# Attention scores of a cross-attention and feed-forward kernel as fp32 matmuls of one head per row quarter

## The chip, the core and the metric

The kernel runs on one core of a Trainium2 chip. The time is the device time of one execution in microseconds (us). The core has five engines that run their own instruction streams and meet at semaphores: TensorE (PE in the profile, its weight loads PEld), VectorE (DVE), ScalarE (ACT), GpSimd (POOL) and SyncE (SP), which issues the DMAs here.

## What is computed

Layernorm, cross-attention over 128 masked keys with 16 heads of 32 columns, residual, layernorm, feed-forward of width 2048, residual. The input is 2 batches of 2048 tokens by 512 columns, all fp32.

```python
x = x + xattn(_layernorm(x), ctx, ctx, mask, ...)     # B, S, D, H = 2, 2048, 512, 16; 128 keys
    qh, kh, vh = heads(q, Wq, bq), heads(k, Wk, bk), heads(v, Wv, bv)       # y = x @ W.T + bias
    scores = jnp.einsum('bhqd,bhkd->bhqk', qh, kh) / math.sqrt(DK)          # DK = 32
    scores = jnp.where(mask == 0, jnp.float32(-1000000000.0), scores)
    weights = jax.nn.softmax(scores, axis=-1)
    out = jnp.einsum('bhqk,bhkd->bhqd', weights, vh) ... @ Wo.T + bo
x = x + ffn(_layernorm(x), W1, b1, W2, b2)            # relu(h @ W1 + b1) @ W2 + b2
```

## The kernel before

The 4096 tokens are cut into 8 blocks of 512 (four tiles of 128). Attention runs over the 8 blocks, which alternate between the two batches; then the feed-forward runs over the same 8 blocks. `all_pairs` writes the first two and the last two attention blocks out and loops over the rest.

An attention block has 16 slots, one for each softmax unit `u`. A unit is 128 tokens by 4 heads (a group of heads `c = u // 4`, a token tile `t = u % 4`), 512 scores per token. The life of a unit runs through four engines. PE makes its scores (`scores`, lines 452 to 454: three fp32r products of 512 columns, lo*hi, hi*lo and hi*hi, against a block-diagonal copy of k, `kbd_hi` and `kbd_lo`). DVE copies them under the mask (L860) and takes the negative maximum (L867); ACT does four exponentials with row sums (`exps`, L683); DVE inverts the sums (`invert`, L847); POOL scales (`scale`, L951); PE transposes (`turn`, L495) three slots after the scores (LAG = 3); ACT copies the result out as `pT` (L675). When a group's four units are out, PE multiplies by v (`p_v`, L508: four heads, each in its own column quarter of the array); ACT and DVE split the result into `oT_hi` and `oT_lo` (L693, L781).

Each engine walks the slots in order and executes its list strictly in that order. In slot `u` DVE does the masked copy of `u`, the inverse of `u - 1`, the maximum of `u`, then what is late from slot `u - 1` (`late`), then a `normalise` (L759) in some slots. Three more pieces of PE work are spread over the slots by the table `STEPS`, in chunks of three fp32r products: the q projection of this block (`q`) and the next (`q0`), the output projection of the previous block (`o`), and the transposes of the next block's normalised tokens (`x`, L467), which ACT and DVE split into `xT_hi` and `xT_lo` (L658, L765). These jobs rotate over three PSUM banks. `PV_SLOTS`, `STATS_SLOTS`, `APPLY_SLOTS`, `BIAS_SLOTS` place the rest.

Ahead of the first block stand the loads, the layernorm of its tokens, the split of Wq and the first k products; k and v of both batches are made inside the first block (`k_product` L535, `v_product` L521). POOL also splits the feed-forward weights into fp32r pairs (`make_weights`, L961 and L965, four parts per chunk of 128 hidden columns), six parts in the last attention block and the others after it. In the feed-forward PE does 24 products of 512 columns per chunk.

Of the kernel before, what the change touches and what calls it, by code (L numbers as in the profile page):

```python
# [76 lines left out]
STATS_SLOTS = {0: 0, 1: 1, 2: 2, 3: 3}  # L77
RSTD_SLOT = 5
APPLY_SLOTS = {6: 0, 7: 1, 8: 2, 9: 3}
BIAS_SLOTS = {1: 0, 4: 1, 7: 2, 8: 3}  # L80

K_SLOTS = {2: 3}
K_OUT_SLOTS = {0: 2, 2: 3}
KBD_HI_SLOTS = {1: 2, 3: 3}
KBD_LOW_SLOTS = {0: 1, 4: 2, 8: 3}
V_SLOTS = {5: 0, 9: 1}
WO_SLOTS = {6 + n: n for n in range(2 * KC)}
N_PRO = TILES + 1


class Block:
# [24 lines left out]
    def jobs(self, slot=None):  # L116

        out, j, h = [], 0, 0
        for s, kind, which in JOBS:
            if self.has(kind):  # L120
                if slot is None or s == slot:

                    job = N_PRO + j if self.first else self.at(len(JOBS), N_PRO - TILES + j)
                    out.append((kind, which, job, self.at(len(JOBS) - TILES, N_PRO + h),
                                (N_PRO + j - (0 if self.first else TILES)) % 3))
                j += 1
                h += kind != "o"
        return out
# [4 lines left out]
    def bank(self, kind, which=0):  # L133

        return next(x[4] for x in self.jobs() if x[:2] == (kind, which))
# [18 lines left out]
FFN_JOB = O_LAST + TILES  # L154
FFN_HI = N_PRO + (len(JOBS) - TILES) * NB - 1

# [7 lines left out]
def build(nc, x, ctxT, mask, wqT, bq, wkT, bk, wvT, bv, woT, bo, w1, b1, w2, b2, x2_dram, out):  # L164
    ctx = ExitStack()
    with ctx:
# [31 lines left out]
        xT_hi = sb("xT_hi", [P, KC, BLOCK], F32R)  # L198
        xT_lo = sb("xT_lo", [P, KC, BLOCK], F32R)
# [27 lines left out]
        chunk_bytes = 4 * D * 4  # L227
# [10 lines left out]
        k_raw = sb("k_raw", [P, GROUPS, B, KEYS], at=oT_at + 4 * GROUPS * BLOCK + 4 * KC * B * KEYS)  # L238
# [5 lines left out]
        S_BANK, T_BANK, PV_BANK, JOB_BANK = bank[0:2], bank[2:4], bank[4], bank[5:8]  # L244
        K_BANK = bank[0:3] + [PV_BANK]
# [18 lines left out]
        job_done = sem("job_done")  # L264
        up_done = sem("up_done")
# [3 lines left out]
        kbd_first_hi = sem("kbd_first_hi")  # L269
        exped = sem("exped")  # L270
        pT_ready = sem("pT_ready")
        job_hi = sem("job_hi")
# [4 lines left out]
        kbd_ready = sem("kbd_ready")  # L277
# [5 lines left out]
        job_out = sem("job_out")  # L283
        oT_ready = sem("oT_ready")
# [12 lines left out]
        kbd_hi_done = sem("kbd_hi_done")  # L297
# [45 lines left out]
        def _(sp):  # L343
# [10 lines left out]
            for t in range(TILES):  # L354
                sp.wait_ge(job_done, t + 1)
# [12 lines left out]
            def attention(blk):  # L368
# [718 lines left out]
```

## Time and profile before

| | us |
|---|---|
| median of 3 runs (lowest, highest) | 1134.42 (1134.33, 1135.5) |
| span of the profiled execution | 1131.3 |
| first scores of the first block | 23.57 |
| attention blocks 2 to 7, each | 47.84 to 49.22 |
| last attention block, to the first feed-forward product | 43.63 |
| feed-forward, its second block to the end | 623.63 |
| busy: PE, DVE, ACT, POOL | 1113.0, 567.2, 430.9, 343.1 |

The span is from the first to the last instruction of one execution. The median of the runs is 3.1 us more than the span. A matmul's record is longer than the time until the next one may start, so PE's rate is read from start to start.

### The profile page before, as it was taken

The numbers are of one execution on the slowest core, as the hardware profiler recorded it, in microseconds if no ns is written. First come the engines' busy times: TensorE is split into PE (matmuls) and PEld (weight loads), VectorE is DVE, ScalarE is ACT, GpSimd is POOL, SyncE is SP. The second block draws the span as 40 slices with busy tenths as digits, with TensorE's granted clock in tenths as the row PEclk, the third lists the DMA queues.
The fourth block names the chain that finished last, engine by engine and source line by source line (L and its number), as shares of the span: only waits on it lengthen the run. The fifth ranks groups of instructions, "written<-read, shape, count | busy, mean of one in ns | idle before, by whom it ended". The sixth has DMA issues, their size and how long they took to land.

```text
span 1131.3 us, 16504 instructions
## 1 busy us (share of the span) xinstructions
PE 1113.0 (98%) x5348; PEld 891.2 (79%) x5348; DVE 567.2 (50%) x1048; ACT 430.9 (38%) x1415; POOL 343.1 (30%) x354
## 2 busy tenths in 40 slices
PE   8999999999999999999999999999999999999998
PEld 7667777777777778888888888888888888888887
DVE  6988888787887843343234224224224224224222
ACT  3798888788788841111111111111111111111110
POOL 5665545455464679912002002002002001000100
PEclk9999999999999999999999999999999999999999
DMA  9012121221214235211002003003003003001000
GB/s 325 12 37 75 55 96 53 90 74 47 84 48 140 94 98 182 75 49 63 1 19 93 0 0 111 0 0 111 0 0 111 0 0 111 0 0 62 14 1 37
DMA packets 46184, 67.00 MB, mean 59 GB/s; under 512 B 4272, under 2 KB 17072, under 8 KB 46128
## 3 DMA queue, kind: packets, MB, share of 16 engines
q1 hardware_dynamic: 45696, 66.34, 17.5%
q8 instruction: 23, 0.38, 0.1%
q14 instruction: 33, 0.27, 0.1%
q10 hardware_dynamic: 432, 0.01, 0.0%
HBM read 49.56 MB, written 16.78 MB: 59 GB/s over the span
## 4 chain that ended last, share of the span: by engine, by line
PE 78%; issue 7%; POOL 6%; DVE 5%; ACT 3%; DMA 0%; POOLq 0%; DVEq 0%; ACTq 0%
PE bank L452 24%; PE bank L454 24%; PE bank L453 24%; POOL pr L951 4%; ACT pr L683 2%; PE bank L495 2%; PE bank L467 2%; PE bank L508 1%; POOL res L942 1%; DVE neg_max L867 1%; DVE sc L860 1%; DVE xn L759 1%; POOL sc L945 0%; DVE stats L749 0%; ACT pT L675 0%
## 5 line engine op out<-in xcount | busy, mean ns | idle before, releaser
L733 ACT ACTIVATE h_raw<-bank,b_col 128x512 f32<-128x512 f32 x128 | 88.3, 691 | 592.7 <-PE bank L454 592.7
L886 DVE CAST h_hi<-h_raw 128x512 fp32r<-128x512 f32 x128 | 63.8, 499 | 456.3 <-ACT h_raw L733 456.3
L683 ACT ACTIVATE pr<-sc,neg_max 128x128 f32<-128x128 f32 x512 | 200.7, 399 | 49.9 <-DVE neg_max L867 49.9
L452 PE MATMUL bank<-w_chunk,h_lo 128*128 128x512 f32 x512 | 200.5, 392 | 0.0
L454 PE MATMUL bank<-w_chunk,h_hi 128*128 128x512 f32 x512 | 199.4, 389 | 0.0
L452 PE MATMUL bank<-xT_hi,w_chunk 128*128 128x512 f32 x512 | 199.4, 389 | 0.0
L454 PE MATMUL bank<-xT_hi,w_chunk 128*128 128x512 f32 x512 | 199.2, 389 | 0.0
L453 PE MATMUL bank<-w_chunk,h_hi 128*128 128x512 f32 x512 | 199.2, 389 | 0.0
L453 PE MATMUL bank<-xT_lo,w_chunk 128*128 128x512 f32 x512 | 199.2, 389 | 0.0
L951 POOL TENSOR_TENSOR pr<-pr,row_inv 128x512 f32<-128x512 f32 x128 | 133.4, 1042 | 174.6 <-DVE row_inv L847 174.3
L942 POOL TENSOR_TENSOR res<-res,b_row 128x512 f32<-128x512 f32 x32 | 45.5, 1453 | 403.8 <-DMA res<-x_between 403.7
L860 DVE COPY_PREDICATED sc<-mask_sb,bank 128x512 f32<-128x512 int32 x128 | 95.5, 746 | 46.6 <-PE bank L454 40.4
L454 PEld LDWEIGHTS bank<-w_chunk,h_hi 128*128 128x128 f32 x512 | 96.1, 188 | 20.1
L454 PEld LDWEIGHTS bank<-xT_hi,w_chunk 128*128 128x128 f32 x512 | 96.1, 188 | 19.9
L452 PEld LDWEIGHTS bank<-xT_hi,w_chunk 128*128 128x128 f32 x512 | 96.1, 188 | 19.9
L453 PEld LDWEIGHTS bank<-xT_lo,w_chunk 128*128 128x128 f32 x512 | 96.1, 188 | 19.9
L453 PEld LDWEIGHTS bank<-w_chunk,h_hi 128*128 128x128 f32 x512 | 96.2, 188 | 19.6
L452 PEld LDWEIGHTS bank<-w_chunk,h_lo 128*128 128x128 f32 x512 | 96.1, 188 | 19.5
L890 DVE TENSOR_TENSOR h_lo<-h_raw,h_hi 128x512 fp32r<-128x512 f32 x128 | 101.2, 790 | 3.4
L683 ACT ACTIVATION_READ_ACCUMULATOR pr<-sc,neg_max 128x1 f32 x512 | 100.4, 196 | 0.0
L867 DVE TENSOR_REDUCE neg_max<-sc 128x4 f32<-128x512 f32 x128 | 85.1, 665 | 0.0
L675 ACT ACTIVATE pT<-bank 128x512 f32<-128x512 f32 x128 | 75.6, 592 | 10.5 <-PE bank L495 10.5
(70 smaller groups left out, 1490.4 us busy)
## 6 DMA issues: line engine op xcount, KB each, us to landing
xn<-in_x SPq DMA_DIRECT2D x32, 256.0 KB, 2.8
res<-in_x SPq DMA_DIRECT2D x32, 256.0 KB, 3.1
x_between<-res SPq DMA_DIRECT2D x32, 256.0 KB, 2.0
xn<-x_between SPq DMA_DIRECT2D x32, 256.0 KB, 2.7
w_stage<-in_w SPq DMA_DIRECT2D x32, 256.0 KB, 3.0
res<-x_between SPq DMA_DIRECT2D x32, 256.0 KB, 3.6
out<-res SPq DMA_DIRECT2D x32, 256.0 KB, 2.1
mask_sb<-in_mask SPq DMA_DIRECT2D x8, 256.0 KB, 3.2
```

The costliest lines, as they stand in the source:

```text
L452: pe.matmul(out_ap, a_lo, b_hi, start=start, stop=False)
L453: pe.matmul(out_ap, a_hi, b_lo, start=False, stop=False)
L454: return pe.matmul(out_ap, a_hi, b_hi, start=False, stop=stop)
L675: act.activation(pT[:, c % 2, :, t * P:(t + 1) * P], T_BANK[u % 2][:, :].rearrange("p (h j) -> p h j", j=P), ACT.Copy).then_inc(pT_ready, 1)
L683: last = act.activation(pr[:, t, j, :], sc[:, t, j, :], ACT.Exp, bias=neg_max[:, t, j:j + 1], accum_out=row_sum[:, t, j:j + 1])
L733: act.activation(h_raw[:, m % 2, :], UP_BANK[m % 2][:, :], ACT.Relu, bias=b1_col[:, m:m + 1]).then_inc(relued, 1)
L860: dve.copy_predicated(sc[:, t], mask_sb[:, blk.b, t, :].unsqueeze(1).to_broadcast([P, 4, KEYS]), S_BANK[u % 2][:, :].rearrange("p (h k) -> ...
L867: dve.tensor_reduce(neg_max[:, t, :], sc[:, t], AX.X, ALU.max, negate=True).then_inc(maxed, 1)
L886: dve.tensor_copy(h_hi[:, m % 2, :], h_raw[:, m % 2, :]).then_inc(hi_done, 1)
L890: dve.tensor_tensor(h_lo[:, m % 2, :], h_raw[:, m % 2, :], h_hi[:, m % 2, :].bitcast(F32), ALU.subtract).then_inc(h_ready, 1)
L942: pool.tensor_tensor(res[:, t, :], res[:, t, :], row[:], ALU.add).then_inc(biased, 1)
L951: pool.tensor_tensor(pr[:, t], pr[:, t], row_inv[:, t, :].unsqueeze(2).to_broadcast([P, 4, KEYS]), ALU.mult).then_inc(scaled, 1)
```

## The change

The scores become plain fp32 matmuls. q stays one fp32 tile `qT` and k one tile `kT`, and head `j` of a group lies in partitions 32j to 32j + 31. For each token tile the four heads are multiplied one after the other, each from its own row quarter into its own PSUM bank (`S_BANK[j]`): 16 matmuls of 32 rows, 128 tokens and 128 keys for each group, at the group's first slot. The split of q, the block-diagonal k, its memsets and its fills go.

A softmax unit is now one head by 512 tokens, with the same number of elements and the same chain of operations. The scores of a group's four units come at once, so DVE copies two units in the group's first slot and one in each of the next two (`COPIES`). Banks: four for scores, two (`RING_BANK`) that turns, p_v products and x transposes take in turn (`RING`), two for jobs. PE's `p_v` and ACT's `oT_out` move from the end to the start of their slot, DVE's `oT_low` to the end of the same slot. `xT` exists twice, once for each parity of the block, and x transposes stand in slots 6 to 9. The k products of groups 2 and 3 move into slot 0 of the first block, the v products into its slots 1 and 2. The space freed holds two weight chunks, and POOL makes 14 parts in the last attention block.

```diff
 STEPS = {
...
+    0: [("q", 1, 0, 2)], 1: [("q", 1, 2, 4), ("q", 2, 0, 1)], 2: [("q", 2, 1, 4)], 3: [("o", 0, 0, 1)],
+    4: [("o", 0, 1, 2)], 5: [("o", 0, 2, 4), ("q", 3, 0, 1)], 6: [("q", 3, 1, 3)], 7: [("q", 3, 3, 4)],
+    8: [("o", 1, 0, 1)], 9: [("o", 1, 1, 3)], 10: [("o", 1, 3, 4), ("o", 2, 0, 2)], 11: [("o", 2, 2, 3)],
+    12: [("o", 2, 3, 4)], 13: [("q0", 0, 0, 3)], 14: [("q0", 0, 3, 4), ("o", 3, 0, 2)], 15: [("o", 3, 2, 4)],
 }
+X_SLOTS = {6: 0, 7: 1, 8: 2, 9: 3}
...
 PV_SLOTS = {3: 3, 7: 0, 11: 1, 15: 2}
+STATS_SLOTS = {1: (0,), 2: (1,), 3: (2, 3)}
+RSTD_SLOT = 4
+APPLY_SLOTS = {5: (0,), 6: (1,), 7: (2, 3)}
+BIAS_SLOTS = {1: 0, 3: 1, 6: 2, 9: 3}
+COPIES = {0: (0, 1), 1: (2,), 2: (3,), 3: ()}
+V_SLOTS = {1: 0, 2: 1}
+W_SLOTS = {u: u - 2 for u in range(2, UNITS)}
+FREE_CHUNKS = 2
...
+RING = []
+for slot in range(UNITS):
+    if slot in PV_SLOTS:
+        RING.append(("pv", PV_SLOTS[slot] - (GROUPS if PV_SLOTS[slot] == GROUPS - 1 else 0)))
+    RING.append(("turn", slot - LAG))
+    if slot in X_SLOTS:
+        RING.append(("x", X_SLOTS[slot]))
...
-        S_BANK, T_BANK, PV_BANK, JOB_BANK = bank[0:2], bank[2:4], bank[4], bank[5:8]
+        S_BANK, RING_BANK, JOB_BANK = bank[0:4], bank[4:6], bank[6:8]
...
+            def ring(blk, kind, which):
+
+                n = RING.index((kind, which))
+                before, back = RING[n - 2], 0 if n >= 2 else 1
+                if before[0] == "turn":
+                    wait(pe, pT_ready, blk.at(UNITS, before[1] + 1 - back * UNITS))
+                elif before[0] == "pv":
+                    wait(pe, oT_ready, blk.at(GROUPS, before[1] + 1 - back * GROUPS))
+                else:
+                    wait(pe, x_out, blk.x_no(before[1]) + 1 - back * TILES)
+                return RING_BANK[n % 2]
+
+            def scores(blk, c):
+                wait(pe, masked, blk.at(UNITS, TILES * c))
+                pe.wait_ge(job_out, blk.q_ready(c))
+                for t in range(TILES):
+                    for j in range(4):
+                        own = slice(j * DK, (j + 1) * DK)
+                        last = pe.matmul(S_BANK[j][:, t * KEYS:(t + 1) * KEYS], qT[own, c % 2, t * P:(t + 1) * P],
+                                         kT[own, c, blk.batch, :], start=True, stop=True)
+                        if t == TILES - 1:
+                            last.then_inc(scored, 1)
...
+            def q_out(job, src, c, units):
+                dve.wait_ge(job_done, job + 1)
+                wait(dve, scored, units)
+                dve.tensor_scalar(qT[:, c % 2, :], src[:, :], bq_col[:, c:c + 1], None, ALU.add).then_inc(job_out, 1)
...
             def attention(blk):
                 for u in range(UNITS):
...
+                    c, j = divmod(u, 4)
+                    for ahead in COPIES[j]:
+                        copy(blk, 4 * c + ahead)
...
-            pool.memset(kbd_lo[:].bitcast(F32), 0.0).then_inc(made, 1)
```

The order on PE around the second x transpose of a looped block shows the new waits. Before (`xT_hi, wq_lo` and its like are q chunks, `ident,xn` is the x transpose, `kbd,qT` the scores, `ident,pr` a turn):

```order
L454 MATMUL bank<-xT_hi,wq_hi 128x512
L161 REGISTER_ALU
L461 REGISTER_ALU [waits job_out]
L467 MATMUL bank<-ident,xn 128x128 [waits normed]
L467 MATMUL bank<-ident,xn 128x128 x3
L161 REGISTER_ALU
L452 MATMUL bank<-kbd_hi,qT_lo 128x512 [waits masked]
L453 MATMUL bank<-kbd_lo,qT_hi 128x512
L454 MATMUL bank<-kbd_hi,qT_hi 128x512
L495 MATMUL bank<-ident,pr 128x128 [waits pT_ready,scaled]
```

PE in slots 6 to 8 of a looped block in the changed kernel, from the first x transpose to the scores of group 2 (`pT,v_sb` is p_v, `kT,qT` the scores):

```order
L483 MATMUL bank<-ident,xn 128x128 x3
L525 MATMUL bank<-pT,v_sb 32x512 [waits pT_ready]
L525 MATMUL bank<-pT,v_sb 32x512 x3
L513 REGISTER_ALU [waits x_out]
L515 MATMUL bank<-ident,pr 128x128 [waits scaled]
L515 MATMUL bank<-ident,pr 128x128 x3
L455 MATMUL bank<-xT_hi_65,wq_lo 128x512
L456 MATMUL bank<-xT_lo_66,wq_hi 128x512
L457 MATMUL bank<-xT_hi_65,wq_hi 128x512
L170 REGISTER_ALU
L480 REGISTER_ALU [waits oT_ready]
L483 MATMUL bank<-ident,xn 128x128 [waits normed]
L483 MATMUL bank<-ident,xn 128x128 x3
L170 REGISTER_ALU
L504 MATMUL bank<-kT,qT 128x128 [waits job_out,masked]
L504 MATMUL bank<-kT,qT 128x128 x15
```

The turn now waits for `x_out` (DVE's split of the first x tile) and the second x transpose for `oT_ready` (DVE's `oT_lo`), and the scores of the next group stand behind both.

DVE in an x slot before (copy, inverse, maximum, then one split):

```order
L860 COPY_PREDICATED sc<-mask_sb,bank 128x512 [waits scored,exped]
L847 RECIPROCAL row_inv<-row_sum 128x4 [waits scaled,exped]
L867 TENSOR_REDUCE neg_max<-sc 128x4 [waits masked]
L763 REGISTER_ALU
L765 TENSOR_TENSOR xT_lo<-bank,xT_hi 128x4x128 [waits job_hi]
```

DVE from slot 7 into slot 8 in the changed kernel:

```order
L841 RECIPROCAL row_inv<-row_sum 128x4 [waits scaled,exped]
L866 TENSOR_REDUCE neg_max<-sc 128x4 [waits masked]
L767 TENSOR_TENSOR xT_lo_74<-bank,xT_hi_73 128x4x128 [waits x_hi_done]
L761 TENSOR_SCALAR xn<-xn,mean_var,rstd 128x512 [waits rstd_ready] x2
L784 TENSOR_TENSOR oT_lo<-bank,oT_hi 128x512 [waits oT_hi_done]
L846 REGISTER_ALU
L853 COPY_PREDICATED sc<-mask_sb,bank 128x512 [waits scored,exped] x2
L841 RECIPROCAL row_inv<-row_sum 128x4 [waits scaled,exped]
```

Four operations and two copies now stand between one maximum and the next inverse, where there were one or two and one copy.

## Rows read from the trace of the kernel before

**Rows 1.** The page: busy time, share of the span, instructions.
```profile
PE 1113.0 (98%) x5348; PEld 891.2 (79%) x5348; DVE 567.2 (50%) x1048; ACT 430.9 (38%) x1415; POOL 343.1 (30%) x354
```
**Rows 2.** Stretches by block: length, busy PE, PEld, DVE, ACT, POOL, clock, DMA.
```profile
23.57:69.65 46.08, 43.08 (x214) 29.68 (x213) 40.67 (x83) 34.68 (x139) 27.88 (x34) 1.00 0.16 51
69.65:117.83 48.18, 47.28 (x260) 35.41 (x256) 39.64 (x78) 41.46 (x162) 25.11 (x28) 1.00 0.16 56
...
310.65:358.49 47.84, 47.09 (x261) 35.51 (x257) 39.27 (x77) 40.35 (x156) 24.71 (x27) 1.00 0.22 73
358.49:402.12 43.63, 42.07 (x240) 31.42 (x237) 38.03 (x74) 38.40 (x152) 27.71 (x29) 1.00 0.32 103
```
**Rows 3.** Timeline of PE: start, length, line, operands; a turn, nine products, p_v.
```profile
208.84 0.60 PE L495 MATMUL bank<-ident,pr 128*128 128x128 f32 x4
209.19 0.48 PE L452 MATMUL bank<-wo_hi,oT_lo 128*128 128x512 f32 x1
...
209.98 0.39 PE L452 MATMUL bank<-wo_hi,oT_lo 128*128 128x512 f32 x1
...
212.03 0.60 PE L495 MATMUL bank<-ident,pr 128*128 128x128 f32 x4
212.56 1.06 PE L508 MATMUL bank<-pT,v_sb 128*32 128x512 f32 x8
213.56 0.50 PE L452 MATMUL bank<-kbd_hi,qT_lo 128*128 128x512 f32 x1
```
**Rows 4.** Timeline of PE: fp32 products of 256 and of 512 columns, full array.
```profile
21.70 1.89 PE L535 MATMUL bank<-ctx_raw,wk_raw 128*128 128x256 f32 x8
...
36.67 3.60 PE L521 MATMUL bank<-wv_raw,ctx_raw 128*128 128x512 f32 x8
```
**Rows 5.** Timeline: a weight load beside a running product.
```profile
208.61 0.39 PE L454 MATMUL bank<-kbd_hi,qT_hi 128*128 128x512 f32 x1
208.61 0.37 PEld L495 LDWEIGHTS bank<-ident,pr 128*128 128x128 f32 x2
```
**Rows 6.** Timeline of ACT and DVE: from one unit's exponentials to the next unit's.
```profile
234.09 0.41 ACT L683 ACTIVATE pr<-sc,neg_max 128x128 f32<-128x128 f32 x1 [0.34 <-DVE neg_max L867]
...
235.56 0.19 ACT L683 ACTIVATION_READ_ACCUMULATOR pr<-sc,neg_max 128x1 f32 x1
235.65 0.58 ACT L675 ACTIVATE pT<-bank 128x512 f32<-128x512 f32 x1
235.78 0.18 DVE L847 RECIPROCAL row_inv<-row_sum 128x4 f32<-128x4 f32 x1 [0.24 <-ACT pr L683]
...
235.88 0.66 DVE L867 TENSOR_REDUCE neg_max<-sc 128x4 f32<-128x512 f32 x1
...
236.57 0.40 ACT L683 ACTIVATE pr<-sc,neg_max 128x128 f32<-128x128 f32 x1 [0.34 <-DVE neg_max L867]
```
**Rows 7.** Timeline of DVE: splits in a row, a masked copy, a normalise alone.
```profile
202.15 1.28 DVE L765 TENSOR_TENSOR xT_lo<-bank,xT_hi 128x512 fp32r<-128x512 f32 x2
203.34 0.68 DVE L781 TENSOR_TENSOR oT_lo<-bank,oT_hi 128x512 fp32r<-128x512 f32 x1
203.94 0.73 DVE L860 COPY_PREDICATED sc<-mask_sb,bank 128x512 f32<-128x512 int32 x1
...
243.87 0.54 DVE L759 TENSOR_SCALAR xn<-xn,mean_var,rstd 128x512 f32<-128x512 f32 x1
```
**Rows 8.** Timeline of POOL and DVE before the first block.
```profile
8.70 3.51 POOL L979 MEMSET kbd_lo<- 128x4096 f32 x1
8.87 4.99 DVE L759 TENSOR_SCALAR xn<-xn,mean_var,rstd 128x512 f32<-128x512 f32 x4 [1.52 <-POOL rstd L938]
13.46 0.87 POOL L929 TENSOR_SCALAR wq_hi<-wq_raw 128x512 fp32r<-128x512 f32 x1 [1.25 <-DMA wq_raw<-in_wqT]
```
**Rows 9.** Timeline of DVE: a normalise beside POOL's work.
```profile
237.04 1.56 DVE L759 TENSOR_SCALAR xn<-xn,mean_var,rstd 128x512 f32<-128x512 f32 x1
```
**Rows 10.** Groups by line: the low half of a weight part on POOL.
```profile
L965 POOL TENSOR_TENSOR w_chunk<-w_stage,w_chunk 128x512 fp32r<-128x512 f32 x32 | 44.1, 1378 | 2.4
```

More of the change, by code:

```diff
@@ L116, in jobs @@
     def jobs(self, slot=None):
-        out, j, h = [], 0, 0
+        out, j = [], 0
         for s, kind, which in JOBS:
@@ L133, in bank, with x_no @@
     def bank(self, kind, which=0):
-        return next(x[4] for x in self.jobs() if x[:2] == (kind, which))
+        return next(x[3] for x in self.jobs() if x[:2] == (kind, which))
+    def x_no(self, t):
+        return self.at(TILES, TILES + t)
     def q_ready(self, c):
@@ L489, in turn, with x_turn @@
-            def turn(blk, u):
-                t = u % TILES
-                pe.wait_ge(scaled, blk.at(UNITS, u + 1))
-                wait(pe, pT_ready, blk.at(UNITS, u - 1))
-                for j in range(4):
-                    last = pe.transpose(T_BANK[u % 2][:, j * P:(j + 1) * P], pr[:, t, j, :], ident[:, :])
-                last.then_inc(turned, 1)
-            def p_v(blk, c):
-                if blk.first:
-                    slot = next(u for u in PV_SLOTS if PV_SLOTS[u] == c)
-                    pe.wait_ge(v_ready, sum(u < slot for u in V_SLOTS))
-                pe.wait_ge(pT_ready, blk.at(UNITS, TILES * (c + 1)))
-                wait(pe, oT_ready, blk.at(GROUPS, c))
+            def x_turn(dst, t, ready):
+                pe.wait_ge(normed, ready)
+                for k in range(KC):
+                    w = slice(k * P, (k + 1) * P)
+                    last = pe.transpose(dst[:, w], xn[:, t, w], ident[:, :])
+                last.then_inc(x_done, 1)
@@ new lines, in turn, with p_v @@
+            def turn(blk, slot):
+                dst = ring(blk, "turn", slot - LAG)
+                of, u = blk.unit(slot - LAG)
+                pe.wait_ge(scaled, of.at(UNITS, u + 1))
+                for t in range(TILES):
+                    last = pe.transpose(dst[:, t * P:(t + 1) * P], pr[:, u % 4, t, :], ident[:, :])
+                last.then_inc(turned, 1)
+            def p_v(blk, c, late_by=0):
+                dst = ring(blk, "pv", c - late_by * GROUPS)
+                of = blk.prev() if late_by else blk
+                pe.wait_ge(pT_ready, of.at(UNITS, TILES * (c + 1)))
@@ L667, in pT_out, with x_hi @@
-            def pT_out(blk, u):
-                c, t = divmod(u, TILES)
-                act.wait_ge(turned, blk.at(UNITS, u + 1))
-                if t == 0:
-                    wait(act, pv_done, blk.at(GROUPS, c - 1))
-                    if blk.first and c == 0:
+            def x_hi(no, src, t, par):
+                act.wait_ge(x_done, no + 1)
+                act.activation(xT_hi[par][:, :, t * P:(t + 1) * P], src[:, :].rearrange("p (k j) -> p k j", j=P),
+                               ACT.Copy).then_inc(x_hi_done, 1)
@@ L674, in pT_out @@
+            def pT_out(blk, slot):
+                of, u = blk.unit(slot - LAG)
+                c, j = divmod(u, 4)
+                act.wait_ge(turned, of.at(UNITS, u + 1))
+                if j == 0:
+                    wait(act, pv_done, of.at(GROUPS, c - 1))
+                    if of.first and c == 0:
                         act.wait_ge(k_done, GROUPS)
-                act.activation(pT[:, c % 2, :, t * P:(t + 1) * P],
-                               T_BANK[u % 2][:, :].rearrange("p (h j) -> p h j", j=P), ACT.Copy).then_inc(pT_ready, 1)
+                act.activation(pT[:, c % 2, j, :], RING_BANK[RING.index(("turn", slot - LAG)) % 2][:, :],
+                               ACT.Copy).then_inc(pT_ready, 1)
```

379 lines of the change are left out of this document (156 added, 223 removed), and 6 rows, old and new, of the table STEPS.

## The prediction

> **What bounds the kernel now.** I read the page first: PE is busy for 1113.0 of 1131.3 us [rows 1]. Then the stretches by block: PE is busy for 47.1 to 47.3 of the 47.8 to 48.2 us of an attention block, at a granted clock of 1.00 (2.4 GHz), and DVE and ACT for about 40 each [rows 2]. So PE sets the end everywhere, in the feed-forward too, which the change doesn't touch. Last I read the timeline for PE's rate and for what would be next. Nine products of 512 columns go from 209.98 to 212.03, so 0.228 each; a turn takes 0.35 to the next product's start; p_v takes 1.0 and, with what it costs the work on both sides (0.53 from the turn to it, where 0.35 is a turn's own), 1.2 [rows 3].
>
> What would be next is a loop of ACT and DVE. The exponentials of a unit start at 234.09 and their last record ends at 235.75; then come the inverse at 235.78, the maximum from 235.88 to 236.54 and the next exponentials at 236.57: 2.48 us [rows 6]. DVE takes the inverse of u - 1 ahead of the maximum of u, so two units never overlap here. Sixteen units need at least 39.7 us, and more in each slot in which DVE has over 1.8 us of other work between a maximum and the next inverse.
>
> **The scores on PE.** Removed are 12 products of 0.228 for each group, 2.74, so 10.9 a block. Added are 16 fp32 matmuls. An fp32 matmul shows as two records of two passes each: eight records of 256 columns go from 21.70 in 1.89, those of 512 columns eight in 3.6 [rows 4], that is 0.22 and 0.43 each. At 128 columns a record needs 0.11 of array time, and a weight load of 128 columns as much, since a turn of four loads takes 0.35 to 0.44 [rows 3]. There are 32 such pairs, in rounds of four quarters. No row shows row quarters. The nearest is p_v, four column quarters: its eight records of 0.43 would take 3.4 one by one, and took 1.06 [rows 3]. I take side by side for row quarters too: 8 rounds of 0.11 and 0.3 for the first load and the drain, 1.2 a group, from the start of the scores to DVE's copy. The bounds are 1.0 (no drain) and 3.8 (all 32 one after the other). In between, 2.0, lies the case that a quarter's next load waits for its own running product: 8 rounds of 0.22. In this trace a load starts at 208.61 beside the product that starts then [rows 5], which speaks against it.
>
> The Trainium skill ("TensorE: Matmul & The Clock Gate", "What overlaps and what doesn't") says that a weight load overlaps a running matmul only when the row group differs. By that rule the scores take 2.0; it is rival 2 below. The trace differs for the full array, where loads and products of the same rows overlap.
>
> With 1.2, PE's work in a block is 47.85 - 10.9 + 4.8 = 41.7, with no wait. If that were all, the gain would be 6 us a block.
>
> **DVE, ACT, POOL.** ACT loses four q_hi a block; DVE's q_out takes the place of q_lo at about the same cost. Copy, inverse, maximum, exponentials and scale have the elements they had. The loop of 2.48 stays. What changes is where DVE's other work lies. A split or a sum costs 0.6 in a row of them (two take 1.28 where one takes 0.68), a copy 0.65 likewise, a normalise 0.45 to 0.54 alone [rows 7] and up to 1.56 beside POOL [rows 9].
>
> **The hand-overs.** I follow one looped block from maximum to maximum (R0 is the end of slot 0's). PE starts turn u - 3 in slot u, and ACT's exponentials in slot u stand behind the copy-out of that turn.
> - R0 to R4: slots 0 to 2 take 2.5 each. Slot 3 has q_out 0.6, oT_lo 0.6, two means 0.2, two copies 1.3, inverse and maximum 0.67: 3.4. Together 10.9.
> - R4 to R8: three slots of 2.48. Then, after maximum 7: DVE splits x tile 0 (0.6), and only then may PE turn unit 4, since the two ring banks are taken; PE adds one chunk (1.1). DVE goes on with two normalises (0.9) and oT_lo (0.6, with its tail 0.7), and x tile 1 waits for that: 2.2 after maximum 7. Then x 1 (0.44), the scores of group 2 (1.2), two copies (1.3), inverse and maximum (0.75): 5.8. Together 13.2.
> - R8 to R12: PE's chain. q_out and x_lo(1) by 1.25, x 2 0.44, slot 9 with two chunks and x 3 2.25, slot 10 with three chunks 2.5, p_v 1.2, slot 11 1.1, scores 1.2, copies 1.3, 0.75: 12.0, against 10.7 of DVE's own.
> - R12 to the next R0: three slots of 2.48. q_out of q0 stands after maximum 15 (0.6); then the scores of the next block (1.2), copies, maximum (2.05): 3.9. Together 11.3.
>
> Sum 47.4. Slots 5 and 6 have a normalise that can run beside POOL's scale, for which I add 0.2: **47.6 a block**, where the six looped and neighbouring blocks before took (358.49 - 69.65)/6 = 48.1 [rows 2]. PE's 6 us are waited away again: the scores stand on the path at three of four groups, and each starts after a hand-over from DVE.
>
> **The first block.** The normalises ahead of it took 4.99 beside the 3.51 memset [rows 8]; alone they take 2.2. The q product then waits for POOL's split of Wq, which lands at 13.46 [rows 8] and takes 4, so it starts near 17.5; its 12 products, q_out and no k product ahead of the scores give their start at 21.2 instead of 23.57: -2.4. But slots 0 to 2 now hold both k products (3.6), both v products (7.0, eight records in 3.6 each [rows 4]) and eight q chunks (5.5). With the scores, a v copy and a turn the next group starts 18.6 after the first, where it is 10.3 in a looped block. ACT and DVE have no work then, and with their loop at its limit they don't catch up: +8.3. Without o chunks R8 to R12 falls back to 10.5: -1.5. The block takes 47.4 + 8.3 - 1.5 = 54.2 instead of 46.1 [rows 2]. Net +5.7.
>
> **The last block** has no q0, but the first feed-forward product stands behind p_v of group 2, which needs the copy-out that ACT does after exponentials 13: R0 + 38.6 + 1.7 + 0.6, p_v 1.2, two turns 0.9, and 3.2 from the scores to R0 make 46.2 instead of 43.6 [rows 2]. POOL makes 14 parts there, up to 1.38 each [rows 10], beside the normalises and scales: 1.5 more. So +4.1. In the feed-forward POOL starts 8 parts further on and stays ahead; if that cover were gone, PE would wait at the chunks, at most 1.4 for a part. The loads of the next tokens are issued by SP when an x transpose is done, as before, and are read ten slots later.
>
> Sum: +5.7 - 6 * 0.54 + 4.1 = **+6.6** on 1131.3, so 1137.9; the median lies 3.1 above the span, 1141.
>
> **Rivals.**
> 1. The hand-overs are hidden, and only DVE's own lists count: 10.9 + 11.5 + 10.7 + 10.6 = 43.7 a block. Six blocks give -26.6, the first +3.5, the last 0: 1111. For it: PE has 6 us of slack a block to run ahead with, DVE waited for PE rather than the reverse, and it decides if PE gets the second x transpose out before DVE comes to oT_lo. Against it: the ring has two banks, and the order on PE puts the scores behind both waits. This is the faster side.
> 2. A quarter's load waits for its product: scores 2.0, +0.8 on three groups and 0.3 on the fourth, 2.7 a block, +21: 1162.
> 3. The quarters don't run side by side at all, so that the change doesn't do what it says: scores 3.8, 2.6 on three groups and 2.1 on the fourth, +9.9 a block: 1220. p_v speaks against it.
>
> **Chances.** My forecast has 0.50, spread from 1125 to 1152 by what each hand-over may be off (0.2 at each of eight in a block is 13 us): of it 0.08 is faster, 0.07 within 0.2% (2.3 us, about what a measurement of this kernel can tell from no change), 0.35 slower. Rival 1 has 0.27, rival 2 0.15, rival 3 0.08. Faster 0.35, same 0.07, slower 0.58. The range leaves out rival 3 and the tail of rival 1: 1106 to 1168.
>
> **What would show it.** In the timeline of PE, four records of the scores starting within some 0.03 and the next four 0.11 later, 1.2 from the first to DVE's copy; if 0.22 or 0.11 for each record alone, rivals 2 or 3. In the waits, PE on x_lo and oT_lo of DVE, DVE's copy on the scores, together some 6 us a block; if PE waits for nothing, rival 1. By block: near 54 for the first, 47.6 for the looped ones. I am wrong if the looped blocks take under 46 or over 50, or if the granted clock leaves 1.00 while PE waits.

## The result, and the profile after

The changed kernel takes 1179.9 us (median, 1177.6 to 1182.1) where the kernel before takes 1134.6 (1134.3 to 1135.5): a ratio of 1.040, 95% interval 1.038 to 1.041. I had said 1141, at most 1168. The sign was right and the size was not. The profiled execution has a span of 1180.2 us; it is the slowest of the four (1182.1), so the splits below add up to 2 us more than the median's would.

The busy time on the page, against [rows 1], and the share of TensorE's clock that was granted in 40 slices of the span:

```profile
PE 1099.3 (93%) x5988; PEld 870.7 (74%) x5988; DVE 550.1 (47%) x1032; ACT 415.1 (35%) x1379; POOL 329.9 (28%) x340
PEclk9969999899998988999999999999999999999999
```

The stretches by block answer to [rows 2]: length, busy PE, PEld, DVE, ACT and POOL, granted clock, DMA share and GB/s. The last row is all of the feed-forward.

```profile
23.89:84.03 60.14, 45.91 (x301) 30.33 (x301) 36.72 (x74) 34.91 (x140) 25.35 (x28) 0.82 0.14 41
84.03:137.95 53.92, 47.59 (x336) 34.77 (x336) 37.14 (x76) 39.28 (x156) 24.56 (x27) 0.88 0.15 50
137.95:188.57 50.62, 42.97 (x336) 31.13 (x336) 37.80 (x77) 38.23 (x153) 24.64 (x27) 0.97 0.22 69
188.57:240.32 51.75, 44.78 (x336) 32.47 (x336) 37.86 (x77) 38.44 (x153) 24.62 (x27) 0.93 0.21 67
...
394.11:450.05 55.94, 42.33 (x316) 29.63 (x317) 38.50 (x76) 38.68 (x153) 33.79 (x35) 0.86 0.30 92
450.05:1180.20 730.15, 726.05 (x3262) 601.08 (x3260) 237.19 (x407) 105.78 (x166) 114.54 (x104) 1.00 0.13 43
```

The whole loss lies in attention. The feed-forward takes 730.2, and took 729.2. Every attention block has a clock under 1.00, and all of them had 1.00 before. Against the 1137.9 that my sum gave, the excess of 42.3 splits into +2.7 before the first scores (23.9, not 21.2), +5.9 in the first block (60.1, not 54.2), +24.5 in the six blocks from 84.03 to 394.11 (310.1, not 285.6), +8.2 in the last (55.9, not 47.7) and +1.0 behind it.

TensorE's timeline through slots 6 to 8 of the looped block from 188.57 answers to [rows 3]: start, length, line, operands, count, and in brackets the idle time before and what ended it.

```profile
206.64 0.60 PE L483 MATMUL bank<-ident,xn 128*128 128x128 f32 x4
207.71 1.07 PE L525 MATMUL bank<-pT,v_sb 128*32 128x512 f32 x8 [0.47 <-ACT pT L683]
211.31 0.65 PE L515 MATMUL bank<-ident,pr 128*128 128x128 f32 x4 [2.54 <-DVE xT_lo L767]
211.72 0.47 PE L455 MATMUL bank<-xT_hi,wq_lo 128*128 128x512 f32 x1
...
212.82 0.93 PE L483 MATMUL bank<-ident,xn 128*128 128x128 f32 x4 [0.17 <-DVE oT_lo L784]
213.69 2.09 PE L504 MATMUL bank<-kT,qT 32*128 32x128 f32 x32
215.71 1.01 PE L515 MATMUL bank<-ident,pr 128*128 128x128 f32 x4
...
219.44 0.73 PE L483 MATMUL bank<-ident,xn 128*128 128x128 f32 x4 [2.02 <-DVE xT_lo L767]
219.97 1.06 PE L515 MATMUL bank<-ident,pr 128*128 128x128 f32 x4
```

The two waits stand where I had put them: turn 4 on VectorE's x_lo of tile 0, and tile 2's transposes on x_lo of tile 1. What I hadn't put into the sum is what follows. From 213.1 to 216.5 and from 219.9 to 223.3 the granted clock is 0.5, 1.2 GHz. The transposes take 0.93 where they take 0.60, and the 32 records of the scores 2.09 where another group takes 1.17:

```profile
188.57 1.17 PE L504 MATMUL bank<-kT,qT 32*128 32x128 f32 x32 [0.33 <-DVE qT L773]
```

VectorE's timeline behind that group, from its q_out to the maximum:

```profile
187.78 0.74 DVE L773 TENSOR_SCALAR qT<-bank,bq_col 128x512 f32<-128x512 f32 x1
188.44 0.68 DVE L784 TENSOR_TENSOR oT_lo<-bank,oT_hi 128x512 fp32r<-128x512 f32 x1
190.04 1.37 DVE L853 COPY_PREDICATED sc<-mask_sb,bank 128x512 f32<-128x512 int32 x2 [0.93 <-PE bank L504]
191.31 0.16 DVE L841 RECIPROCAL row_inv<-row_sum 128x4 f32<-128x4 f32 x1
191.39 0.65 DVE L866 TENSOR_REDUCE neg_max<-sc 128x4 f32<-128x512 f32 x1
```

The records of a group come in eight rounds of four, 7 ns apart within a round and 0.112 between rounds (0.21 behind the first), and the next instruction starts 1.10 after the first record. So the quarters do run side by side. The copy starts after 1.47, where I had 1.2.

### The profile page after: what moved, and what is told of

Same layout as the page of the kernel before. It is cut to its first block, busy times and chain, and to the rows that moved or that the text cites. A ratio compares the mean times of both kernels' runs of the same rounds, so it can differ in the third digit from the quotient of the medians.

```text
span 1180.2 us, 17570 instructions
## 1 busy us (share of the span) xinstructions
PE 1099.3 (93%) x5988; PEld 870.7 (74%) x5988; DVE 550.1 (47%) x1032; ACT 415.1 (35%) x1379; POOL 329.9 (28%) x340
## 4 chain that ended last, share of the span: by engine, by line
PE 75%; DVE 11%; ACT 6%; issue 5%; DMA 1%; POOL 1%; DVEq 1%; SPq 0%; ACTq 0%
PE bank L455 22%; PE bank L456 22%; PE bank L457 22%; ACT pr L691 6%; PE bank L504 4%; DVE neg_max L866 3%; PE bank L483 3%; PE bank L515 2%; DVE xn L761 2%; DVE qT L773 1%; DVE xT_lo L767 1%; PE bank L525 1%; DVE sc L853 1%; DVE row_inv L841 1%; DVE stats L751 1%
## 5 line engine op out<-in xcount | busy, mean ns | idle before, releaser
L941 POOL TENSOR_TENSOR res<-res,b_row 128x512 f32<-128x512 f32 x32 | 45.4, 1450 | 409.9 <-DMA res<-x_between 409.9
L515 PEld LDWEIGHTS bank<-ident,pr 128*128 128x128 f32 x512 | 63.6, 151 | 71.7 <-POOL pr L950 23.5
L515 PE MATMUL bank<-ident,pr 128*128 128x128 f32 x512 | 87.8, 299 | 29.5 <-DVE xT_lo L767 19.9
L853 DVE COPY_PREDICATED sc<-mask_sb,bank 128x512 f32<-128x512 int32 x128 | 90.9, 737 | 51.2 <-PE bank L504 51.1
L691 ACT ACTIVATION_READ_ACCUMULATOR pr<-sc,neg_max 128x1 f32 x512 | 96.5, 188 | 0.0
```

What stands on the lines that cost most here:

```text
L515: last = pe.transpose(dst[:, t * P:(t + 1) * P], pr[:, u % 4, t, :], ident[:, :])
L691: last = act.activation(pr[:, j, t, :], sc[:, j, t, :], ACT.Exp, bias=neg_max[:, j, t:t + 1], accum_out=row_sum[:, j, t:t + 1])
L853: dve.copy_predicated(sc[:, j], mask_sb[:, blk.b], S_BANK[j][:, :].rearrange("p (t k) -> p t k", k=KEYS)).then_inc(masked, 1)
L941: pool.tensor_tensor(res[:, t, :], res[:, t, :], row[:], ALU.add).then_inc(biased, 1)
```

## Experiments

Theory A: the hand-overs hold the block, and each of TensorE's waits costs again by the clock behind it. Its rivals: the narrow products lower the clock by themselves (B); the clock is a by-product off the path (C); VectorE's list in slot 7 holds the block wherever the scores stand (D). Later ones are named where they came up. In the timelines of the experiments the line numbers are a few higher; the operands tell the step.

`fill_idle(n, bank)` is a new function of n identity transposes. The last `if` of e2 stands behind slot 15. Ratios are to the kernel before, on the same chip. "A looped block" in the text and tables is the mean of the second to the seventh block (51.7 in the changed kernel), and "Rn to Rm" is the time between the ends of the maxima of units n and m.

**Is it the clock? Fill the waits (e1).**

```diff
+ if u == 7:
+     pe.wait_ge(masked, blk.at(UNITS, 5))
+     fill_idle(20, S_BANK[0])
  if not (blk.first and u < LAG):
      turn(blk, u)
...
+ if u == 8:
+     pe.wait_ge(masked, blk.at(UNITS, 9))
+     fill_idle(16, S_BANK[0])
  x_turn(ring(blk, "x", t), t, blk.x_no(t) + 1)
...
+ fill_idle(24, S_BANK[3])
  pe.wait_ge(wq_ready, KC // 2)
```

> The changed kernel with TensorE kept busy where it waited: 20 extra identity transposes into score bank 0 (free there) ahead of turn 4's wait in slot 7, 16 more ahead of the x transposes of slot 8, 24 more ahead of the first q product, all thrown away. Nothing else moves. Theory A (the wait costs twice: once as a wait, and once because the granted clock falls to 0.5 behind it, so that the scores of group 2 take 2.09 us instead of 1.17 and the turns and products around them double): the granted clock stays near 1.00, R4 to R8 (the time between the row maxima of unit 4 and of unit 8) falls from 15.2 to about 13.7, R8 to R12 from about 14 to 12.5, a looped block from 51.7 to about 49, the time from 1180 to about 1160. Rival C (only the waits cost, the clock is a by-product off the path): a looped block stays at 51.7 and the time at 1180. Rival B (the narrow products of 32 rows lower the clock by themselves): the half-clock stretches stay where they are, and so does the time.

1165.3 us, ratio 1.025 (1.022 to 1.028): 14.6 us come back from work that is thrown away. TensorE's timeline in slot 7, and one looped block:

```profile
151.77 2.40 PE L481 MATMUL bank<-ident 128*128 128x128 f32 x20
154.32 0.66 PE L520 MATMUL bank<-ident,pr 128*128 128x128 f32 x4
...
156.49 1.17 PE L509 MATMUL bank<-kT,qT 32*128 32x128 f32 x32
```

```profile
131.13:180.62 49.49, 45.75 (x373) 33.86 (x373) 37.89 (x77) 38.26 (x153) 24.69 (x27) 1.00 0.22 70
```

R4 to R8 falls from 15.15 to 14.0, R8 to R12 from 14.0 or 12.5 (with or without a second stretch at half clock) to 12.5. Theory A holds, and rivals B and C fall: the scores are the same, turn 4 starts as late behind its p_v as before (3.55, where the changed kernel has 3.60), and only the clock differs. 14.6 is a third of the excess and too low a price for the clock: in the profiled execution of e1 one R12 to R0 takes 17.4 and not 11.7, by a stall told in the last section. Without it, the six blocks from the second to the seventh would give back 14 us of their 24.5, and the whole some 20 of 42.3. Half clock is left in the first and the last block of e1, so 20 is a lower bound. But the clock isn't the whole: the looped blocks of e1 take 49.1 and not 47.6.

**What a group of scores costs (e3, e4).** e3 computes each group twice over in place, e4 turns the order of its loops:

```diff
- for t in range(TILES):
-     for j in range(4):
+ for j in range(4):
+     for t in range(TILES):
```

> The changed kernel with each group of scores computed twice over in place (64 records instead of 32, the second pass writes the same numbers). If the four row quarters run side by side throughout, a group takes 2.3 us instead of 1.17 and each hand-over gets 1.1 us longer: 4.4 us a looped block, about 1215 for the whole. If the added work of TensorE by itself kept its clock up (theory: the clock goes by how busy TensorE is, not by what follows a wait), part of that comes back: group 2 would run at full clock, a looped block would get about 3 us back, and the time would be near 1190. Theory A: the wait of 2.5 us ahead of turn 4 is still there, the clock still falls behind it, group 2 takes 4.2 us, and the time is 1215 or a little more.

> The changed kernel with the 16 score products of a group in another order: the four token tiles of one head (one row quarter, one bank) first, then those of the next head, so that neighbours share their quarter. If the quarters run side by side only because neighbours lie in different quarters, a group takes 3.5 to 3.8 us (32 x 0.11) instead of 1.17, each hand-over gets 2.4 us longer, a looped block about 61 and the time about 1255. If TensorE's queue lets a later quarter overtake, it stays at 1.17 and 1180.

e3: 1206.5 us, 8.5 under the 1215 that I expected, ratio 1.063 (1.061 to 1.065), mean clock 0.968. e4: 1239.3, ratio 1.092 (1.090 to 1.094). A group at full clock in e3, and in e4 with the turn behind it:

```profile
153.40 2.07 PE L505 MATMUL bank<-kT,qT 32*128 32x128 f32 x64
```

```profile
206.86 2.82 PE L504 MATMUL bank<-kT,qT 32*128 32x128 f32 x32 [0.33 <-DVE qT L773]
209.61 0.66 PE L515 MATMUL bank<-ident,pr 128*128 128x128 f32 x4
```

Thirty-two more records add 0.90, eight rounds of 0.112, and 26.6 us in all, 3.3 a block: the scores do stand on the path, at three of four groups in full (R12 to R0 grows by 0.9) and at the fourth in part (R0 to R4 by 0.6). More work in the same place doesn't keep the clock up. In e4 the same 32 records take 2.75 to the turn, not 1.10; it lies below my 3.5, since a quarter's first records start while the one before it still has some to run. The concurrency of the change hangs on its loop order.

**Scores a slot earlier (e2).**

```diff
- if j == 0:
...
-     scores(blk, c)
+ if blk.first and u == 0:
+     scores(blk, 0)
+ if j == 3 and c < GROUPS - 1:
...
+     scores(blk, c + 1)
...
+ if not blk.last:
+     scores(blk.next(), 0)
```

> The changed kernel with the scores of a group issued one slot earlier on TensorE: at the end of the place where slot 3, 7 and 11 begin (ahead of their p_v product and turn) and at the end of slot 15 for the next block, instead of ahead of slot 4, 8, 12 and 0. The score banks are free there, since the last copy of a group is in slot 2 of the four. Theory A (the hand-over between groups, scores queued behind a turn that waits for VectorE's x_lo, is what holds a block, and the clock falls behind that wait): a looped block falls to 44 to 46.5 us, near the loop of VectorE and ScalarE (43.7), the granted clock is 0.97 or more, and the time is about 1180 - 6 x 6 - 8 = 1136, 1120 to 1150. Rival D (the transposed-x and oT_lo steps of VectorE in slot 7 hold TensorE whatever the place of the scores): the wait of 2.5 us at turn 4 stays and delays the next turns instead; a looped block stays at 50 to 52, the time at 1170 to 1185.

1149.9 us, ratio 1.012 (1.010 to 1.014). It gives 30 us back. A looped block takes 48.1, R4 to R8 12.05. The wait for x_lo is still 2.2 us, and nothing urgent stands behind it. Theory A is right in direction and D is wrong, but 48.1 is 1.6 above what A allowed.

**More of the hand-over moved (e5, e6, e7, e9, e10).** In e5 also the masked copies go one slot ahead, and all four groups' scores stand at the head of slots 3, 7, 11 and 15, with q0's steps in slots 12 and 13. e6 takes a normalise out of slot 7 and puts q3's steps, two now, ahead of turn 4. e7 adds e8's weights (below) and e1's transposes ahead of the first q product. e9 makes two changes at once: ScalarE's exponentials go ahead of its oT_hi and pT copies in slots 3, 7, 11 and 15, and TensorE's scores go behind p_v and turn, except in slot 7. e10 adds e11's edit (below). The lines here are two of e5's edits, one of e6's, and e9's on ScalarE.

```diff
- COPIES = {0: (0, 1), 1: (2,), 2: (3,), 3: ()}
+ COPIES = {0: (1,), 1: (2,), 2: (3,), 3: ()}
...
+ if j == 3 and not (blk.last and u == UNITS - 1):
+     copy(*((blk, u + 1) if u + 1 < UNITS else (blk.next(), 0)))
...
- APPLY_SLOTS = {5: (0,), 6: (1,), 7: (2, 3)}
+ APPLY_SLOTS = {5: (0,), 6: (1,), 7: (2,), 8: (3,)}
...
+ if u in PV_SLOTS:
+     exps(blk, u)
  if u in PV_SLOTS and blk.pv(u):
      oT_out(blk, u)
  if not (blk.first and u < LAG):
      pT_out(blk, u)
- exps(blk, u)
+ if u not in PV_SLOTS:
+     exps(blk, u)
```

> The changed kernel with the hand-over between groups taken apart on both sides: TensorE issues a group's scores at the head of slot 3, 7, 11 and 15 (the last for the next block, with the steps of q0 in slots 12 and 13 so that its q is there), and VectorE takes the masked copy of every unit one slot ahead, also the first of a group (it was two copies in the group's first slot, behind the scores). Theory A (the hand-overs are what a block loses above the loop of 2.48 us a slot): R0 to R4 and the others fall from 11.5 to 12.6 in the kernel with early scores to 10 to 11 each, a looped block to 42 to 45 us, the time to about 1149 - 7 x 3.7 = 1123, 1112 to 1132. Rival D (the wait at turn 4 for x_lo and the full slot 7 of VectorE hold the block): R4 to R8 stays at 12, a looped block at 46.5 to 48, the time at 1137 to 1150.

> The kernel of e5 with slot 7 relieved: the normalises of tokens 2 and 3 in slots 7 and 8 (both stood in 7), and TensorE's q3 steps of slot 7 (two of four now) ahead of turn 4, where it waited 2.2 to 2.5 us for x_lo. Theory A: that wait shrinks to under 1 us, no half-clock stretch is left in a looped block, R4 to R8 falls by 1 to 2 us against e5, the time by 8 to 14 us. Rival C: only the order of the wait changes, R4 to R8 and the time stay as in e5 within 3 us.

> The kernel of e6 with 11 weight parts in the last block, from slot 5 (behind the root of slot 4), instead of 14 from slot 2, and 24 transposes that are thrown away ahead of the first q product. Theory A: the last block loses its wait for the root and its half-clock stretches, 4 to 8 us; the first scores come at 22.8 instead of 23.9; the weights that are made later cost less than 2 us at the start of the feed-forward. Against e6 -4 to -8 us. If the parts taken out of the last block are wanted at once by the feed-forward, the gain is given back there: within 2 us of e6.

> The kernel of e7 with another order in slots 3, 7, 11 and 15: ScalarE takes the four exponentials of the slot ahead of its oT_hi and pT copies (it took them behind), and TensorE issues the next group's scores behind p_v and turn (not in slot 7). In e5 to e7 the maxima of unit 3, 7, 11 and 15 were followed by their exponentials only 1.5 to 2.5 us later, since ScalarE stood at the pT copy of a turn that had not been done. Theory E (that is the whole of what was left of a hand-over once the scores and copies were early): R0 to R4 falls from 11.5 to about 10.1, R4 to R8 from 12.7 to 10.7, R8 to R12 from 12.5 to 10.5, a looped block from 48.2 to 42.5 to 44.5, the time from 1158 to about 1125. Rival F (TensorE itself is the bound by then, 42 to 43 us of work in a block and waits of its own for the ring banks): a looped block 46 to 48, the time 1145 to 1158.

> The kernel of e9 with the row maxima of a slot ahead of the reciprocals of the slot before on VectorE, so that maxima, exponentials and reciprocals are no longer one chain of 2.48 us a slot. Theory E: a looped block is then bound by TensorE's own 42 to 43 us, and falls 0 to 1.5 us below e9; the time 1112 to 1126. Rival F: no change against e9 within 3 us, since TensorE's waits for the ring banks set the pace.

| run | us | ratio (95%) | looped block |
|---|---|---|---|
| e5 | 1156.5 | 1.019 (1.018 to 1.021) | 48.9 |
| e6 | 1165.2 | 1.025 (1.022 to 1.028) | 48.8 |
| e7 | 1158.5 | 1.020 (1.017 to 1.023) | 49.0 |
| e9 | 1164.3 | 1.025 (1.022 to 1.028) | 50.1 |
| e10 | 1146.5 | 1.010 (1.009 to 1.012) | 47.9 |

Four of the five expectations missed. e7 lies 6.7 below e6, as expected (4 to 8), though only 3 of it are in the last block (54.1 in e6, 51.2 in e7). In all five, one block of the six has 1.8 to 3.1 more in its R12 to R0, at the turn of the hardware loop (last section), so 0.3 to 0.5 of each mean isn't the edit's: without it, e5's are within 0.5 of e2's. e6's looped blocks from 114 us on have no half clock left, e5's have one such stretch each, and R4 to R8 is 12.7 in both: with nothing urgent behind it, the half clock cost nothing here.

Three engines' timeline in e5, around the exponentials of unit 3, shows why the copies bought nothing:

```profile
188.26 1.17 PE L507 MATMUL bank<-kT,qT 32*128 32x128 f32 x32 [0.53 <-DVE qT L778]
189.36 1.07 PE L528 MATMUL bank<-pT,v_sb 128*32 128x512 f32 x8
190.36 0.66 PE L518 MATMUL bank<-ident,pr 128*128 128x128 f32 x4
190.49 0.60 ACT L710 ACTIVATE oT_hi<-bank 128x512 fp32r<-128x512 f32 x1 [1.33 <-PE bank L528]
191.05 0.60 ACT L688 ACTIVATE pT<-bank 128x512 f32<-128x512 f32 x1
191.55 0.39 ACT L696 ACTIVATE pr<-sc,neg_max 128x128 f32<-128x128 f32 x1
```

The scores wait for q_out, p_v and the turn stand behind them, ScalarE waits for both, and unit 3's exponentials start 1.5 after their maximum (190.04). The hand-over went from copies to exponentials. In e9 the exponentials start at once, and the wait moves on: oT_hi is late, so oT_lo is, and the second turn behind p_v has no ring bank. As e9 moved the scores too, its loss isn't shown to be the exponentials' alone. TensorE in e9:

```profile
194.56 0.65 PE L523 MATMUL bank<-ident,pr 128*128 128x128 f32 x4 [1.64 <-DVE oT_lo L806]
```

**The weights of the last block (e8).**

```diff
- W_SLOTS = {u: u - 2 for u in range(2, UNITS)}
+ W_SLOTS = {u: u - 5 for u in range(5, UNITS)}
```

> The changed kernel with only this moved: 11 weight parts in the last block, from slot 5, instead of 14 from slot 2. My working priced the parts at +1.5 us for the last block, which took 55.9 us where 46.2 + 1.5 were expected. If the parts ahead of the root cause most of that (root, normalise, x transposes late, clock down), the last block falls from 55.9 to 50 to 52 and the time from 1180 to about 1175. If the last block is long for the reasons of the others (waits at slot 7 and 8, clock), it stays at 54 to 56, and the time at 1179 to 1181.

1175.5 us, ratio 1.035 (1.033 to 1.037). `W_SLOTS` is now also shorter: 11 parts from slot 5, not 14 from slot 2. The last block, against 55.94:

```profile
394.32:445.76 51.44, 40.49 (x316) 28.47 (x317) 38.34 (x76) 38.11 (x151) 33.62 (x35) 0.90 0.33 101
```

It gives 4.4 us, all of it there: R4 to R8 falls from 19.05 to 16.21 and R8 to R12, where less of it is at half clock, from 13.7 to 12.4. In the changed kernel, POOL and VectorE in that block (slots 4 to 6) read:

```profile
411.33 0.62 POOL L960 TENSOR_SCALAR w_chunk<-w_stage 128x512 fp32r<-128x512 f32 x1
411.91 0.21 POOL L935 TENSOR_TENSOR rstd<-mean_var,eps 128x4 f32<-128x4 f32 x1
412.20 1.02 POOL L937 TENSOR_TENSOR rstd<-rstd,minus_half 128x4 f32<-128x4 f32 x1
413.25 1.26 DVE L761 TENSOR_SCALAR xn<-xn,mean_var,rstd 128x512 f32<-128x512 f32 x1 [2.42 <-POOL rstd L937]
```

The root stood behind halves of weight parts (this one, and two more since 406.24), and VectorE's whole list waited 2.42 us for it. In e8 VectorE doesn't wait for the root.

**The loop's floor (e11, e12, e13, e14).** My sums stand on 2.48 us a slot, [rows 6]. e11 breaks that chain alone. e12 is e2 and e11 together, e13 adds e6's two edits, e8's weights and e1's 24 transposes, and e14 is e11's edit on the kernel before.

```diff
- if not (blk.first and u == 0):
-     invert(*blk.unit(u - 1))
  dve.wait_ge(masked, blk.at(UNITS, u + 1))
  dve.tensor_reduce(neg_max[:, j, :], sc[:, j], AX.X, ALU.max, negate=True).then_inc(maxed, 1)
+ if not (blk.first and u == 0):
+     invert(*blk.unit(u - 1))
```

> The changed kernel with only this: the row maxima of a slot ahead of the reciprocals of the slot before on VectorE. It takes away the 2.48 us floor of a slot, on which all of my sums stood, and leaves the hand-overs. If the floor matters in the 12 slots that run at it, R0 to R4 and the others fall by 0.2 to 0.6 us a slot, a looped block from 51.7 to 46 to 49, the time to 1140 to 1160. If the scaling that follows the reciprocals (a slot's turn waits for it) is what is late, the turns get later by the time of the maxima, and the time is 1175 to 1195.

> The two edits that paid most, together on the changed kernel: scores issued one slot earlier on TensorE (e2, 1150 us) and the row maxima ahead of the reciprocals on VectorE (e11, 1155 us). Theory G (the lost time is made of two things that add: scores queued behind waiting turns, with the clock they cost, and the chain of 2.48 us through maxima, exponentials and reciprocals): R0 to R4 10.3 to 10.6, R4 to R8 11 to 12, R8 to R12 11.5 to 12.5, R12 to R0 10.9, a looped block 44 to 46.5, the time 1149 - 7 x 2.5 = 1131, 1120 to 1142: level with the kernel before or under it. Rival F (both edits take the same slack, and TensorE's waits for the ring banks set 47 to 48 us a block, as in e10): 1143 to 1150.

> The kernel of e12 with slot 7 relieved as in e6 (normalises of tokens 2 and 3 in slots 7 and 8, TensorE's q3 steps ahead of turn 4), 11 weight parts in the last block from slot 5 as in e8, and 24 transposes thrown away ahead of the first q product. Theory G: the last block loses 4 to 6 us as in e8, the half-clock stretches around slot 7 go, and the time is 5 to 9 us below e12. Rival F: under 4 us below e12.

> The kernel before, with only the row maxima of a slot ahead of the reciprocals of the slot before on VectorE (the edit of e11). The kernel before is bound by TensorE, which is busy for nearly all of a block of 48.1 us and shows a granted clock of 1.00. If that is what bounds it, maxima that come earlier change nothing, 1132 to 1137, and the gain of e12 and e13 is one that only the changed kernel can take. If the chain of 2.48 us also bounds part of the kernel before, it falls to 1110 to 1128, and the comparison of e13 with the kernel before is unfair to it.

| run | us | ratio (95%) | looped block | clock |
|---|---|---|---|---|
| e11 | 1154.8 | 1.019 (1.017 to 1.021) | 47.8 | 0.988 |
| e12 | 1130.7 | 0.997 (0.995 to 0.998) | 45.7 | 0.992 |
| e13 | 1127.1 | 0.992 (0.990 to 0.995) | 45.4 | 0.991 |
| e14 | 1135.0 | 1.000 (0.999 to 1.001) | 48.2 | 0.997 |

e11: TensorE in slot 7, and the block around it.

```profile
198.53 0.65 PE L515 MATMUL bank<-ident,pr 128*128 128x128 f32 x4 [2.53 <-DVE xT_lo L767]
```

```profile
176.65:224.34 47.69, 41.53 (x337) 29.79 (x336) 38.23 (x76) 37.93 (x154) 24.70 (x27) 1.00 0.22 73
```

The edit gives 25 us alone, from the floor and from the clock together: R12 to R0 falls from 11.7 to 10.7, R0 to R4 from 10.9 to 10.5, and R4 to R8 and R8 to R12 to 14.0 and 12.5, where e1 has them. So 1.4 of the 3.9 that a looped block loses are the floor's, and most of the rest is the clock's; why the clock stays up here isn't shown. 1.8 us more lie before the first scores, where the edit changes nothing. With the early scores the gains nearly add (49 of 55 us), theory G. A looped block and the last one in e13:

```profile
167.18:212.58 45.40, 41.41 (x337) 29.87 (x336) 37.91 (x76) 37.70 (x154) 24.67 (x26) 1.00 0.26 77
348.87:396.27 47.40, 38.42 (x318) 26.84 (x317) 38.25 (x75) 37.64 (x152) 33.22 (x35) 0.94 0.36 112
```

e13 is 0.8% faster than the kernel before. 3.6 us apart from e12, it is just under rival F's bound of 4, so its edits are worth less here than I thought: the last block falls from 48.8 to 47.4 and the looped ones by 0.4, and the first one, with two stretches at half clock, grows from 51.9 to 54.6. e14 is a control. The edit that is worth 25 us on the changed kernel is worth nothing (1.000) on the kernel before, whose TensorE is the bound. The other edits were not tried on it. But e13's six blocks from the second on are 16.7 us shorter than those of the kernel before, where TensorE's idle time adds up to 5.4, so new orders alone can't give that (the first and the last block lose 8.5 and 3.8 again). So the gain of e13 comes, in the main, from the smaller scores, once the orders on TensorE and VectorE let them be used: TensorE has 41.4 us of work in a block instead of the 47.1 of [rows 2], and still waits for 4.

## Why the prediction was wrong, point by point

**Scores.** Right in kind: quarters side by side, 8 rounds of 0.11. From start to copy I had 1.2 and it is 1.47, which adds 0.25 to each of the three groups on the path. Rival 3 fell (e4 shows what it would look like). Rival 2 fell too: a quarter's next load does not wait for its own running product, as the rounds are 0.112 apart and not 0.22. The rule of the Trainium skill ("TensorE: Matmul & The Clock Gate", "The mechanism", under "What overlaps and what doesn't"), that only another row group's load overlaps, would have made it 2.0 us a group; here the measurement decides against it.

**Hand-overs.** The mechanism was right, with its three places. Term by term, predicted, then measured in the changed kernel, then with the clock kept up (e1): R0 to R4 10.9, 10.9, 10.9; R4 to R8 13.2, 15.15, 14.0; R8 to R12 12.0, 12.5 or 14.0, 12.5; R12 to R0 11.3, 11.7, 11.7. Their sum was to be 47.4 and is 49.1 at full clock. The terms were too small by 0.4 to 0.8 at three of the four group changes, 10 us over six blocks; 0.25 of each is the latency above, and the rest wasn't traced.

**The clock: the step that failed.** I wrote each of TensorE's steps behind a wait at the rate of [rows 3], and set "if the granted clock leaves 1.00 while PE waits" only as a condition for being wrong. It left, and the sum had nothing for it. In looped blocks one or two stretches at half clock lie behind the waits of slots 7 and 8, on the path of group 2's scores, and cost 1.2 to 2.7 us a block, 14 us over six blocks. Filling the waits gave 14.6 us in all, and some 20 without the stall of e1. PE's 6 us of freed time were not only waited away, as I had said. They also slowed what was left.

**First block.** The second group of scores came 18.6 after the first, as worked out. The start was late by 2.7. POOL's split took longer, so that the q product began at 18.38 instead of 17.5, and behind its wait it ran at half clock:

```profile
18.38 0.66 PE L455 MATMUL bank<-xT_hi,wq_lo 128*128 128x512 f32 x1 [3.02 <-issue]
18.84 0.63 PE L456 MATMUL bank<-xT_lo,wq_hi 128*128 128x512 f32 x1
```

Products 0.43 apart instead of 0.228, for eight of twelve, are 1.6 of it. The fall is not bound to that wait: in e2 and e11, whose program is the same up to there, TensorE waited as long (3.08 and 3.04), kept the full clock, and the first scores came at 22.2 and 22.1. TensorE in e2:

```profile
18.25 0.47 PE L458 MATMUL bank<-xT_hi,wq_lo 128*128 128x512 f32 x1 [3.08 <-issue]
```

The rest of the block had the half clock from 56.0 to 73.1 and from 79.9: +5.9. In e1, with less half clock there, it takes 58.2, so the clock is part of that; how much the rest of my working missed isn't shown.

**Last block.** The working gave 1.5 to the weight parts. Moved behind the root and cut to 11, they take 4.5 less (e8), by the root that they delayed and the clock behind it. I had priced POOL's added work by what it does to its neighbours, not by what stands behind it in POOL's own order. The rest of the +8.2 is clock (0.86) and hand-overs, not taken apart. **Feed-forward:** untouched, as said.

**Rival 1, the faster side,** needs the orders changed. The changed kernel as written is nowhere near it. With e13's order a block takes 45.4, against its 43.7. What holds the last 4 us of TensorE's waits is open: in the block shown e13 has them on x_lo (1.4), oT_lo (1.4), q_out (0.6) and a normalise (0.5), and no run took them away one by one.

## What to carry to other kernels

Work taken off the bounding engine can be worth nothing until the orders of the engines that feed it are written anew: here the same edit was +4.0% as given and -0.8% with the orders on TensorE, VectorE and POOL changed. When you free TensorE, price each of its new waits twice, once as a wait and once for what runs behind it at half clock. And before you add a step to an idle engine, ask what stands behind it in that engine's list.

## What the runs showed of the hardware

- The granted clock falls to 1.2 GHz behind some waits and not behind others. In the changed kernel it fell behind a wait of 2.54 for x_lo; in e11 there is a wait of 2.53 at the same turn, another of 2.37 in the next slot, and the block shows 1.00. Before the first scores the same program kept the clock in one execution and lost it in another. What decides it was not tried.
- Neighbouring records in four row quarters run four at a time (1.10 us for 32), neighbours in one quarter mostly one at a time (2.75; 32 steps of 0.112 would be 3.6).
- In e1 TensorE stood twice in the middle of a group of scores, 2.28 and 2.29 us, with nothing to wait for that the profile shows, at the turn of the hardware loop between the fourth and the fifth block, and ran at half clock behind it. No such wait is there in the changed kernel, and it made that block's R12 to R0 17.4 us long. e1 has 72 instructions more in the loop, and its page lists 38 packets of instructions on queue 8 where the changed kernel's has 27, which would fit a load of code. But e3 has more added instructions in the loop and 42 such packets, and TensorE has no such stall in it, so the cause stays open. At the same turn VectorE stands for 2.4 to 2.9 us with nothing to wait for that the profile shows, in the kernel before and in e5, e6, e7, e9 and e10, not in the changed kernel. TensorE's timeline in e1, and the row of its page:

```profile
231.56 0.49 PE L509 MATMUL bank<-kT,qT 32*128 32x128 f32 x4 [2.28 <-issue]
234.34 2.08 PE L509 MATMUL bank<-kT,qT 32*128 32x128 f32 x28 [2.29 <-issue]
```

```profile
q8 instruction: 38, 0.62, 0.2%
```

The same row of the changed kernel, and of e3:

```profile
q8 instruction: 27, 0.44, 0.2%
```

```profile
q8 instruction: 42, 0.69, 0.2%
```

VectorE's timeline at that turn, in the kernel before:

```profile
216.85 0.75 DVE L860 COPY_PREDICATED sc<-mask_sb,bank 128x512 f32<-128x512 int32 x1 [2.39 <-issue]
```
